# Draining a pipelined graph kernel: the last two graphs one by one in PSUM banks of their own

### Which function is being tuned?

```python
h = relu(layernorm(x))
# first layer: a filter network on every edge, then two dense layers per node
g = exp(coeff * (adj[:, :, :, None] - offsets) ** 2)        # 64 gaussians of each edge
Wf = (ssp(g @ W1.T + b1) @ W2.T + b2) * adj[:, :, :, None] ** 2
y = sum_j (h @ Wa.T)[j] * Wf[:, j]                         # over the neighbours
x = x + ssp(y @ Wd1.T + bd1) @ Wd2.T + bd2
# second layer, on the graph itself
h = relu(layernorm(x))
for _ in range(2):
    h = silu((adj @ h) @ W + b)
x = x + h
```

### Which lines change?

The last pair (graphs 62 and 63) leaves the paired path. Each of the two goes through the dense layers alone, on tiles of 128 columns instead of 256, in a PSUM bank of its own (`late_ps`), in spare SBUF tiles of `KG`. The loop now ends after `NB + 2` steps, and each engine gets a `drain` with the order of the instructions of the last two pairs and of what is left of the pair before them (`third` is graphs 60 and 61, `fourth` graphs 58 and 59). The bias, power and norm of the late graphs are divided anew between VectorE, GpSimd and ScalarE. The result of each late graph is stored by a DMA of its own. The part of the flag that depends on the weights alone (`find_bound`) moves from step 65 to the prologue of VectorE. Products of ones: 6, 16, 14 and 18 in the drain, where there were 32, 50, 6, 44 and 6. ScalarE's silu is cut into three stages instead of two, called in the same order within the loop.

```diff
+        half_nb = NB // 2
+        late_ps = [psX[:, 1, 0:P], psT[:, 2, 0, :]]
+        late_zs, late_abs, late_exp, late_ln, late_sig, late_gate, late_hnT = (KG[0][:, t, :, :] for t in range(7))
+        late_hs = [KG[0][:, t, :, :] for t in range(7, TILES)]
+        late_x2 = KG[1][:, 0, :, :]
...
 @block.tensor
-                if last_pair(s):
-                    keep_warm(psT[:, 0, 0, :], 32)
...
-                if last_pair(s):
-                    keep_warm(psT[:, 0, 0, :], 6)
...
-                if last_pair(s) and n == 1:
-                    keep_warm(psT[:, 0, 0, :], 44)
-                if last_pair(s + 2) and n == 2:
-                    keep_warm(psT[:, 0, 0, :], 50)
...
+            def late_hidden(k):
+                pe.wait_ge(S["yT_d"], NB - 1 + k)
+                if k == 0:
+                    pe.wait_ge(S["ex_d"], 3 * half_nb)
+                else:
+                    pe.wait_ge(S["msg_d"], TILES * NB)
+                mm(late_ps[k], Wd1T, yT[:, k, :]).then_inc(S["dp"], 1)
+            def late_features(k):
+                pe.wait_ge(S["dsp_d"], half_nb + k)
+                mm(late_ps[k], dsp[:, k, :], Wd2T).then_inc(S["ep"], 1)
+            def late_neighbours(k, n):
+                if n == 1:
+                    pe.wait_ge(S["h2_d"], NB - 1 + k)
+                    pe.wait_ge(S["adjT_d"], half_nb)
+                else:
+                    pe.wait_ge(S[f"late_st{k}"], 1)
+                mm(late_ps[k], late_hs[n - 1][:, k, :], adjT[(half_nb - 1) % RING][:, k, :])\
+                    .then_inc(S[f"late_hp{k}"], 1)
+            def late_layer(k, n):
+                pe.wait_ge(S[f"late_hc{k}"], n)
+                mm(late_ps[k], late_hnT[:, k, :], lw).then_inc(S[f"late_z{k}"], 1)
+            def drain():
+                b, c = Batch(NB + 2), Batch(NB + 3)
+                fourth, third = Batch(NB - 6), Batch(NB - 4)
+                warm = psT[:, 0, 0, :]
+                expands(b, 0)
+                filter_pair(b, 0)
+                into_features(third)
+                scatter_pair(b, 0)
+                expands(b, 2)
+                layer(fourth, 2)
+                filter_pair(b, 2)
+                scatter_pair(b, 2)
+                expands(b, 4)
+                filter_pair(b, 4)
+                scatter_pair(b, 4)
+                expands(b, 6)
+                filter_pair(b, 6)
+                late_hidden(0)
+                scatter_pair(b, 6)
+                expands(b, 8)
+                filter_pair(b, 8)
+                scatter_pair(b, 8)
+                scatter_pair(c, 0)
+                neighbours(third, 1)
+                scatter_pair(c, 2)
+                late_features(0)
+                layer(third, 1)
+                late_hidden(1)
+                keep_warm(warm, 6)
+                late_neighbours(0, 1)
+                pe.wait_ge(S["flags_d"], 1)
+                mm(psX[:, 0, 0:1], ones[:, :], flags[:, :]).then_inc(S["count_d"], 1)
+                keep_warm(warm, 16)
+                late_features(1)
+                late_layer(0, 1)
+                keep_warm(warm, 14)
+                late_neighbours(1, 1)
+                neighbours(third, 2)
+                late_layer(1, 1)
+                layer(third, 2)
+                keep_warm(warm, 18)
+                late_neighbours(0, 2)
+                late_neighbours(1, 2)
+                late_layer(0, 2)
+                late_layer(1, 2)
+            drain()
...
 @block.vector
-            def find_flags():
+            def find_bound():
...
+                dve.wait_ge(S["bound_d"], 4)
+                v.tensor_scalar(bound[:, 2:3], bound[:, 2:3], SAFE, None, ALU.is_gt).then_inc(S["bound_d"], 1)
+            def find_flags():
                 dve.wait_ge(S["oo_d"], NB // 2)
...
             statistics(second, 1)
+            find_bound()
             steps(dve, step)
...
+            def late_bias(k):
+                dve.wait_ge(S["dp"], half_nb + k)
+                dve.wait_ge(S["dsp_d"], half_nb - 1)
+                v.tensor_scalar(ds[:, k, :], late_ps[k], bd1c, None, ALU.add).then_inc(S["ds_d"], 1)
+            def late_softplus(k):
+                dve.wait_ge(S["dln_d"], half_nb + k)
+                dve.wait_ge(S["ep"], half_nb - 1)
+                v.scalar_tensor_tensor(dsp[:, k, :], ds[:, k, :], 0.0, dln[:, k, :], ALU.max, ALU.add)\
+                 .then_inc(S["dsp_d"], 1)
+            def late_residual(k):
+                dve.wait_ge(S["ep"], half_nb + k)
+                dve.wait_ge(S["xb_d"], half_nb)
+                v.tensor_tensor(late_x2[:, k, :], late_ps[k], xb[:, k, :], ALU.add).then_inc(S["x2_d"], 1)
+            def late_statistics(k):
+                dve.wait_ge(S["x2_d"], half_nb + k)
+                dve.wait_ge(S["mv2_d"], NB - 2)
+                v.bn_stats(bn2[:, k, :], late_x2[:, k, :]).then_inc(S["bn2_d"], 1)
+                dve.wait_ge(S["bn2_d"], NB - 1 + k)
+                dve.wait_ge(S["nm2_d"], half_nb - 1)
+                v.bn_aggr(mv2[:, k, :], bn2[:, k, :]).then_inc(S["mv2_d"], 1)
+            def late_deviations(k):
+                dve.wait_ge(S["mv2_d"], NB - 1 + k)
+                dve.wait_ge(S["h2_d"], NB - 2)
+                v.tensor_scalar(tt2[:, 0, k:k + 1], mv2[:, k, 1:2], EPS, None, ALU.add).then_inc(S["ve2_d"], 1)
+            def late_shift(k):
+                dve.wait_ge(S["rs2_d"], half_nb + k)
+                v.scalar_tensor_tensor(nm2[:, k:k + 1], mv2[:, k, 0:1], -1.0, rs2[:, k:k + 1], ALU.mult, ALU.mult)\
+                 .then_inc(S["nm2_d"], 1)
...
+            def late_result(k):
+                dve.wait_ge(S[f"late_st{k}"], 2)
+                dve.wait_ge(S["o_out1"], 16 * (NB // 4 - 1))
+                v.tensor_tensor(res[1][:, k, :], late_x2[:, k, :], late_hs[2][:, k, :], ALU.add)\
+                 .then_inc(S["late_res"], 1)
+            def drain():
+                b = Batch(NB + 2)
+                fourth, third = Batch(NB - 6), Batch(NB - 4)
+                d4, d3 = fourth.pair, third.pair
+                residual(third)
+                lists_and_messages(b, 0)
+                statistics2(third, 0)
+                silu(d4, 2, 0)
+                statistics2(third, 1)
+                sum_out(Batch(NB - 2))
+                lists_and_messages(b, 2)
+                silu(d4, 2, 1)
+                lists_and_messages(b, 4)
+                lists_and_messages(b, 6)
+                late_bias(0)
+                silu(d4, 2, 2)
+                lists_and_messages(b, 8)
+                late_softplus(0)
+                late_residual(0)
+                late_statistics(0)
+                sum_out(Batch(NB - 1))
+                late_deviations(0)
+                silu(d3, 1, 0)
+                late_shift(0)
+                late_bias(1)
+                late_softplus(1)
+                late_residual(1)
+                late_statistics(1)
+                late_deviations(1)
+                silu(d3, 1, 1)
+                late_shift(1)
+                silu(d3, 1, 2)
+                late_silu(0, 1, 0)
+                dve.wait_ge(S["count_d"], 1)
+                v.tensor_copy(flag[:, :], psX[:, 0, 0:1]).then_inc(S["flag_d"], 1)
+                late_silu(1, 1, 0)
+                late_silu(0, 1, 1)
+                silu(d3, 2, 0)
+                late_silu(1, 1, 1)
+                late_silu(0, 1, 2)
+                late_silu(1, 1, 2)
+                silu(d3, 2, 1)
+                late_silu(0, 2, 0)
+                late_silu(1, 2, 0)
+                silu(d3, 2, 2)
+                late_silu(0, 2, 1)
+                late_silu(1, 2, 1)
+                late_silu(0, 2, 2)
+                late_silu(1, 2, 2)
+                late_result(0)
+                late_result(1)
+            drain()
...
 @block.scalar
+            def late_norm(k):
+                act.wait_ge(S["nm2_d"], half_nb + k)
+                a(late_hs[0][:, k, :], late_x2[:, k, :], ACT.Relu, bias=nm2[:, k:k + 1], scale=rs2[:, k:k + 1])\
+                    .then_inc(S["h2_d"], 1)
+            def late_neighbours_out(k, n):
+                act.wait_ge(S[f"late_hp{k}"], n)
+                a(late_hnT[:, k, :], late_ps[k], ACT.Copy).then_inc(S[f"late_hc{k}"], 1)
...
+            def drain():
+                fourth, third = Batch(NB - 6), Batch(NB - 4)
+                d4, d3 = fourth.pair, third.pair
+                silu(d4, 2, 0)
+                silu(d4, 2, 1)
+                second_norm(third)
+                silu(d4, 2, 2)
+                late_softplus_of_d(0, 0)
+                late_softplus_of_d(0, 1)
+                late_softplus_of_d(0, 2)
+                neighbours_out(third, 1)
+                late_norm(0)
+                late_softplus_of_d(1, 0)
+                late_softplus_of_d(1, 1)
+                late_softplus_of_d(1, 2)
+                silu(d3, 1, 0)
+                silu(d3, 1, 1)
+                late_neighbours_out(0, 1)
+                late_norm(1)
+                silu(d3, 1, 2)
```

(137 more changed lines are left out.)

15 lines of the change are left out of this document (2 added, 13 removed).

### Where does the old version spend its time?

The page is one execution under the profiler, slowest core; times in us unless marked ns, Lnnn a source line. Parts: engine busy times, 40 slices in busy tenths (PEclk is TensorE's granted clock), DMA queues, the critical chain, the costliest instruction groups (busy, mean ns, idle before and its releaser), DMA issues.

```text
span 771.0 us, 20913 instructions
## 1 busy us (share of the span) xinstructions
PE 751.0 (97%) x5730; PEld 666.0 (86%) x5730; DVE 662.2 (86%) x2863; ACT 646.2 (84%) x1283; POOL 355.8 (46%) x611
## 2 busy tenths in 40 slices
PE   7799999999999999999999999999999999999995
PEld 6588898889898899889889988989988988998884
DVE  5778889999888999988998988899998899898763
ACT  3777889889889888988988988988898898888863
POOL 5724345544435554444555444455444455522211
PEclk9999999999999999999999999999999999999999
DMA  3211212102212211221220221121121121011100
GB/s 113 56 56 57 56 40 64 61 29 63 64 41 62 64 33 55 63 63 41 63 63 27 64 63 49 53 64 49 40 64 58 45 63 57 26 49 50 51 15 15
DMA packets 47026, 40.68 MB, mean 53 GB/s; under 512 B 4800, under 2 KB 38208, under 8 KB 46912
## 3 DMA queue, kind: packets, MB, share of 16 engines
q1 hardware_dynamic: 46912, 39.35, 17.2%
HBM read 34.81 MB, written 4.52 MB: 51 GB/s over the span
## 4 chain that ended last, share of the span: by engine, by line
PE 92%; issue 2%; ACT 2%; DVE 2%; DMA 1%; POOL 1%; SPq 0%; DVEq 0%; POOLq 0%; ACTq 0%
PE psT L331 42%; PE psY L331 21%; PE psM L331 14%; PE psX L331 11%; PE psX L399 1%; PE psM L416 1%; PE psM L427 1%; DMA eb<-edge_values 0%; DVE Wsc L637 0%; DMA cst<-in_packed 0%; ACT KG L950 0%; DVE msg L645 0%; ACT ex L899 0%; ACT dsq L967 0%; DMA edge_values<-erow 0%
## 5 line engine op out<-in xcount | busy, mean ns | idle before, releaser
L331 PE MATMUL psT<-parts,Q 128*128 128x384 f32 (+1 forms) x1280 | 265.4, 330 | 6.3 <-DVE Wsc L637 5.2
L950 ACT ACTIVATE KG<-psT 128x512 f32<-128x512 f32 x320 | 188.7, 590 | 62.3 <-PE psT L331 57.5
L637 DVE SCALAR_TENSOR_TENSOR Wsc<-KG,cst,psT 128x128 f32<-128x128 f32 x640 | 195.6, 343 | 22.6 <-ACT KG L950 15.0
L331 PEld LDWEIGHTS psT<-parts,Q 128*128 128x128 f32 x1280 | 190.5, 190 | 10.9 <-DVE Wsc L637 4.0
L331 PE MATMUL psY<-Wsc,msg 128*128 128x128 f32 x1280 | 198.3, 278 | 0.0
L645 DVE SCALAR_TENSOR_TENSOR msg<-psT,eT,KG 128x128 f32<-128x128 f32 x640 | 193.9, 344 | 1.4 <-PE psY L331 0.9
L331 PE MATMUL psT<-wT,hid 128*128 128x128 f32 x1280 | 194.7, 274 | 0.3 <-DVE msg L645 0.3
L331 PEld LDWEIGHTS psY<-Wsc,msg 128*128 128x128 f32 x1280 | 168.3, 192 | 18.1 <-issue 16.3
L331 PEld LDWEIGHTS psT<-wT,hid 128*128 128x128 f32 x1280 | 171.8, 191 | 2.7 <-issue 1.0
L1103 POOL TENSOR_SCALAR tt<-mv 128x2 f32<-128x2 f32 x32 | 7.5, 233 | 283.8 <-DVE mv L627 283.8
L904 ACT ACTIVATE hid<-ex,half_c 128x768 f32<-128x768 f32 (+1 forms) x96 | 95.8, 998 | 0.0
(11 more groups left out here) (102 smaller groups left out, 1175.2 us busy)
## 6 DMA issues: line engine op xcount, KB each, us to landing
eb<-edge_values SPq DMA_DIRECT2D x128, 160.0 KB, 3.1
adjin<-in_adj SPq DMA_DIRECT2D x32, 128.0 KB, 3.0
xin<-in_x SPq DMA_DIRECT2D x32, 128.0 KB, 3.0
xpost<-in_x SPq DMA_DIRECT2D x32, 128.0 KB, 3.0
out<-res SPq DMA_DIRECT2D x32, 128.0 KB, 2.9
edge_values<-erow SPq DMA_DIRECT2D x64, 5.0 KB
iota<-in_slots SPq DMA_DIRECT2D x1, 320.0 KB, 5.3
cst<-in_packed SPq DMA_DIRECT2D x1, 320.0 KB, 5.7
```

The lines of the kernel that those rows point to most:

```text
L331: return nc.tensor.matmul(o, a, b, start=start, stop=stop)
L637: v.scalar_tensor_tensor(Wsc[b.p4][:, t * P:(t + 1) * P], KG[b.p4][:, t, 0, :], tcol[:, t:t + 1], psT[:, bank(b, t), 1, :], ALU.is_equal, ...
L950: a(KG[b.p4][:, t - 1:t + 1, :, :], psT[:, k:k + 2, 0:3:2, :], ACT.Copy).then_inc(S["gc_d"], 1)
```

### What were the times without the change?

| | |
|---|---|
| median of three runs | 773.04 us (772.61 to 773.21) |
| profiled execution: its own time | 772.81 us |
| profiled execution: span | 771.0 us |
| TensorE busy | 751.0 us (97%) |
| VectorE busy | 662.2 us (86%) |
| ScalarE busy | 646.2 us (84%) |
| GpSimd busy | 355.8 us (46%) |
| mean granted TensorE clock | 0.998 |

### What was predicted before the run?

TensorE was taken to bound the loop, hardly touched by the change, so the gain could only come from the drain. The sum was 773.0 - 1.2 + 0.3 = 772.1 us, range 769.6 to 773.8.

### Did it help?

| | before | after |
|---|---|---|
| median of 20 runs | 773.09 us (772.39 to 775.81) | 772.80 us (769.92 to 774.29) |
| mean of the 20 runs | 773.6 us | 772.3 us |
| profiled execution: its own time, span | 772.81, 771.0 us | 772.85, 770.8 us |

A forecast was written before the change was run, and what follows sets the result against it.

The forecast's parts named there:

- the sign: Whole kernel: faster 0.41, same 0.50, slower 0.09.
- The narrow links: Drain, about ten links per engine: 128 columns save 1.3 us on VectorE, 0.9 on ScalarE, about 1 from one-graph matmuls.
- No longer waiting in the one bank: Drain: the last graph no longer waits in the one bank for the pair before, worth another 1.5 us.
- Three chains meeting on ScalarE: Drain, behind the last norm: some 27 activations, about 9 to 10 us, leave the last result only 0.5 to 1.5 us earlier.
- the prediction's figure for the graph alone: Drain: without other chains beside it, the last graph would end 4.5 to 5 us earlier.
- The second store: End of the drain: a second store behind the first gives back a few tenths of a us.
- The bound operations fit in the gap of 2.80 us at no cost: VectorE's prologue: five operations, at most 0.4 us each, cost nothing; leaving step 65 they bring at most a few tenths.
- The strongest way to a loss: Drain: with 54 products instead of 138 TensorE's clock falls, eight chain products take twice their time, 775.0 us; slower 0.09.

### Why was the prediction right, and where steps of it were not?

The prediction was 772.1 us with a range of 769.6 to 773.8, a small gain as a little less likely than no change; measured were 772.80 us in the median and 1.8 us less in the ratio (0.9977, 0.9966 to 0.9988). The time was in the range and the sign right, but two errors of about 2 us each cancelled, and that was luck: the drain gained more than the prediction gave it, and falls of TensorE's clock in the start, which it did not have, took most of that away from the median. Undisturbed runs of the changed kernel lie at 770.3 us.

The main cause of the measured gain is the shorter drain. From the last copy of sums to the end of the span it took 22.2 us before and 19.2 after, with 0.3 us given back because the copy itself comes later. Among the runs in which the clock held in the start the kernel before took 772.9 us and the changed one 770.3, which is this 2.7 us. In every other profile of the new drain with graphs 62 and 63 one by one and nothing left out the same distance was found (19.3 with the bound operations put back, 19.2 with products of ones in the start), and in every profile of the old one 22.2.

**The narrow links: right.** The prediction took 128 columns instead of 256 to save 0.13 us on VectorE and about 0.09 on ScalarE per link, together with the matmuls 3.2 us on the last chain. Measured were 0.29 against 0.42 us on VectorE and 0.31 against 0.42 on ScalarE. With both graphs taken together in a bank of their own, and TensorE kept busy so that its clock held, the distance from copy to end was 21.6 us, so one by one is worth 2.4 us on the chain, net of what graphs 62 and 63 then cost each other; in the times it was 1.4 us (770.3 against 771.6 in the undisturbed runs), since one by one the last copy comes about 1 us later. The Trainium skill, page "VectorE: DVE Perf Modes", section "The TRN2 errata — SBUF-src ops pay a fixed extra latency per instruction", gives ScalarE 224 cycles plus one per column at 1.2 GHz for operands in SBUF. An estimate from these figures of that page is 0.29 us for 128 columns and 0.40 for 256. The trace agrees, 0.31 and 0.42 us. Half the columns save about a quarter of the time of one link, but the two halves together keep the engine busy for 0.62 us instead of 0.42.

**No longer waiting in the one bank, 1.5 us: over-sized.** The kernel with both graphs together, in a bank of their own and in the new order, has 0.6 us less than before from copy to end (21.6 against 22.2), and about 0.7 us less up to the copy; bank and order were not tested apart. The trace of before could have told the first. Its `dsp` ended at 752.43, and the matmul that waited for it and for the bank began at 752.91, so about half a microsecond was waiting for the bank (timeline of the kernel before):

```profile
752.01 0.42 DVE L729 SCALAR_TENSOR_TENSOR dsp<-ds,dln 128x256 f32<-128x256 f32 x1 [0.42 <-ACT dln L918]
...
752.91 0.68 PE L331 MATMUL psM<-wT,dsp 128*128 128x128 f32 x4 [0.56 <-ACT hnT L995]
```

**Three chains meeting on ScalarE: right in kind, its price far too high.** The prediction let the last graph end 4.5 to 5 us earlier if alone, and only 0.5 to 1.5 us earlier beside graph 62 and the pair before, so it priced the meeting at some 3.5 us. With the second silu of graphs 60 and 61 left out the distance from copy to end fell from 19.2 to 17.8 us: 1.4 us for the meeting with that silu. That is 4.4 us below the kernel before, near the prediction's figure for the graph alone, though graph 62 was still beside it. This price is the step of the sum that failed: the whole drain brings 2.7 us net where 0.9 was forecast.

Two things in it were wrong. Behind the last norm it counted 27 activations, eight of them for the pair before, and 9 to 10 us of ScalarE's work; there were 25, six of them for that pair, and with the norm itself ScalarE was busy for 7.95 us of 10.2, not full:

```profile
757.20:767.40 10.20, 4.73 (x38) 3.73 (x38) 4.88 (x16) 7.95 (x26) 0.86 (x1) 1.00 0.00 1
```

And that count covers only the stretch behind the norm, where little was gained: from the end of graph 63's norm to the end of the last result it took 11.0 us before (757.57 to 768.57) and 10.4 after (757.67 to 768.10). The other 2.7 of the 3.3 us lie ahead of it: from the copy to the end of the norm it took 8.8 us before (748.77 to 757.57) and 6.1 after (751.61 to 757.67). A smaller slip is that the 19.4 us from copy to result and the 10.6 us from norm to result end where the result operation begins, so that 19.4 and 2.4 do not add up to the 22.2 us of the whole stretch.

**The second store, a few tenths: right.** From the last result to the end 2.7 us against 2.4.

**The bound operations fit in the gap of 2.80 us at no cost: right for the gap, silent on the clock.** They ran from 10.15 to 10.96 us and VectorE still waited 2.68 us for ScalarE behind them; with them alone moved in the old kernel, the runs in which the clock held took 772.5 to 773.0 us, as without. What the prediction did not have is that the kernel's start depends on TensorE's clock. In the profiled execution of the changed kernel the granted clock was 0.67 from 15 to 20 us and 0.66 from 30 to 35, and the first copy of sums came 2.5 us later than in that of the kernel before, where it was 1.00. The kernel before has the same two groups of runs, 2.2 us apart, with 7 of 20 runs in the upper one; the changed kernel had 13 of 20. With products of ones behind every pair of expansions in the first two steps the clock was 1.00 from 10 to 60 us in the profiled execution of both kernels, and the times of each kernel lay within 1.4 us, but for one run of the 24, at a cost of about 2 us. This supports that TensorE did not have enough to do there. It does not prove it, for five of the 12 runs of the changed kernel with these products still had a mean clock of 0.994 or 0.995, against 0.996 to 0.998 in the others. The Trainium skill, page "TensorE: Matmul & The Clock Gate", section "What's actually happening", says that the gate follows how busy the engine has been recently, and has two levels. The traces agree on the levels, 0.50 and 1.00 in the windows that lie within one state. On the activity they agree where a pause came first (0.50 behind a pause of 2.75 us, in the last paragraph here), while in the start nearly the same work gave 0.67 in one execution and 1.00 in another.

**Whether the bound operations make the clock fall oftener stays open.** With them alone moved to the prologue of the old kernel 8 of 12 runs were in the upper group, in the full change 13 of 20; the kernel before had 34 of 86, the new drain without them 6 of 12 above 771 us. Over every kernel timed in this study that has them in the prologue and no products of ones in the start, it is 29 of 59 runs, or 30 (those with graphs 62 and 63 taken together had 6 of 12 and 2 of 9, and the one without the second silu of graphs 60 and 61 had none or one of 6); with them in their old place it is 40 of 98. These shares are too close to tell apart. And before the fall at 17 us TensorE did the same work with the same pauses (0.76 and 1.24 us) in the profiled executions of the kernels before and after, only 0.2 us later in the changed one, and it fell in one and not in the other. In times: the new drain alone gave 0.9971 (0.9957 to 0.9985), the full change 0.9977 (0.9966 to 0.9988), which does not tell them apart.

**The strongest way to a loss, the clock falling in the drain because it has fewer products of ones: did not come in the profile of the change.** The clock was 1.00 until 764 us with 54 products instead of 138. That the mechanism is real was shown with graphs 62 and 63 taken together and the products as in the change: behind a pause of 2.75 us the clock was 0.50 from 755 to 760 us. With 56 products of ones in place of 14 ahead of that pause it was 1.00, and the drain 1.1 us shorter (21.6 against 22.7 us from copy to end).

### What carries over to other kernels?

At the end of a pipeline, where each instruction waits for the one before, cut the last item in halves that run beside each other: each link gets shorter (0.42 to 0.31 us on ScalarE), as long as the engine has room for both (7.95 of 10.2 us busy here). Count the operations of each chain from the code, and reckon the gain over the whole chain: here 2.7 of the 3.3 us lay in the stretch ahead of the last norm. Before judging a change of 2 us, look at single runs and at the clock in the start: two groups 2 us apart move a median by more than the change does, and one profile may come from either.

### What was not expected of the hardware?

By the times, the clock of TensorE fell in the start of about four of ten runs of the unchanged kernel. In the profiled execution of the changed kernel it fell at 17 us, with pauses of no more than 1.24 us in the matmuls ahead of it; the kernel before, with the same work up to there, had 1.00 between 15 and 20 us where this one had 0.67. Timeline of TensorE in the kernel after, ahead of and behind the fall:

```profile
14.74 0.85 PE L350 MATMUL psT<-parts,Q 128*128 128x384 f32 x4 [0.76 <-DVE Wsc L717]
15.42 0.38 PE L435 MATMUL psM<-cst,adjin 128*128 128x128 f32 x2
17.05 0.37 PE L350 MATMUL psM<-upper,maskN 128*128 128x128 bf16 x2 [1.24 <-DVE adjT L775]
17.18 2.48 PE L350 MATMUL psT<-parts,Q 128*128 128x384 f32 x8
...
21.09 1.42 PE L350 MATMUL psT<-parts,Q 128*128 128x384 f32 x8
```

Eight expansions took 2.48 us at 17.18 and 1.42 at 21.09. Also unexpected: two executions with the same work up to 9 us were 0.9 us apart there (ScalarE's copy of the transposed norm at 8.49 and 9.39 us). In the later one TensorE's instructions took nearly twice as long from the first matmul on loaded weights on (12 products of ones in 1.49 us against 0.83), with a granted clock of 1.00 on record for both. In the opening of a kernel the durations tell more than that figure.
